# Experts stage: the first weight matrix of a slot loaded from memory by SyncE, not kept on chip and copied by ScalarE

### Which function is being tuned?

```python
xn = (xt - mu) * jax.lax.rsqrt(var + LN_EPS)
xe = xn[None, :, :] * ln_g[:, None, :] + ln_b[:, None, :]
h = jax.nn.gelu(jnp.einsum('end,edh->enh', xe, W1) + b1[:, None, :], approximate=False)
y = jnp.einsum('enh,ehd->end', h, W2) + b2[:, None, :]
y_tok = jnp.transpose(y, (1, 0, 2))
sel = jnp.take_along_axis(y_tok, top_idx[:, :, None], axis=1)
out = (weights[:, :, None] * sel).sum(axis=1)
```

### What does the change do?

`w1`, which held all experts' first matrices, is gone, and so is ScalarE's copy. SyncE first loads W2 and b2 of all experts as before, waits for the last of them, then runs the slots' loop itself: for each slot it reads the expert's number and loads that expert's W1 from memory into `w1_now`, once the hidden matmuls of two slots before have read the buffer. The semaphore `staged` becomes one for each buffer, counted by 16 for a transfer. The wait for `ready`, which ScalarE's copy held, now stands before the output matmuls on TensorE.

```diff
--- before.py
+++ after.py
@@ -2273,7 +2273,6 @@
 def stage_experts(nc, a, t):
     with ExitStack() as ctx:
         ident = sb(nc, ctx, "e_ident", [P, P])
-        w1 = sb(nc, ctx, "e_w1", [P, EXPERTS, H2 * HID])
         w2 = sb(nc, ctx, "e_w2", [P, EXPERTS, HC * D])
         b1 = sb(nc, ctx, "e_b1", [P, EXPERTS, HC])
         b2 = sb(nc, ctx, "e_b2", [P, EXPERTS, D])
@@ -2304,11 +2303,11 @@
         x_ps = ps(nc, ctx, "e_x_ps", [P, 512])
         h_ps = ps(nc, ctx, "e_h_ps", [P, 4, 512])
         y_ps = ps(nc, ctx, "e_y_ps", [P, 512])
-        w_ok, x_mm, x_ok, y_mm, y_ok, staged = sems(nc, ctx, "e", "w_ok x_mm x_ok y_mm y_ok staged")
+        w_ok, x_mm, x_ok, y_mm, y_ok = sems(nc, ctx, "e", "w_ok x_mm x_ok y_mm y_ok")
         consts, step_ok, pad_ok, padded, ready, meta_ok, weight_ok, wy_ok, at_ok, settled, added, token_ok = sems(
             nc, ctx, "e", "consts step_ok pad_ok padded ready meta_ok weight_ok wy_ok at_ok settled added token_ok")
         expert_in = sems(nc, ctx, "e", " ".join(f"expert_in{e}" for e in range(EXPERTS)))
-        rows_in, h_mm, biased, gelu_ok = (sems(nc, ctx, "e", f"{n}0 {n}1") for n in "rows_in h_mm biased gelu_ok".split())
+        rows_in, h_mm, biased, gelu_ok, staged = (sems(nc, ctx, "e", f"{n}0 {n}1") for n in "rows_in h_mm biased gelu_ok staged".split())
         TABLES = 13
         block = ctx.enter_context(nc.Block())
 
@@ -2348,14 +2347,24 @@
             sp.dma_start(ln[:], a["ffn_ln"]).then_inc(w_ok, 16)
             sp.dma_start(b1[:], a["ffn_b1"]).then_inc(w_ok, 16)
             for e in range(EXPERTS):
-                sp.dma_start(w1[:, e, :].rearrange("p (k n) -> p k n", k=H2), a["ffn_W1"][e].rearrange("(k p) n -> p k n", p=P)).then_inc(expert_in[e], 16)
                 sp.dma_start(w2[:, e, :].rearrange("p (k n) -> p k n", k=HC), a["ffn_W2"][e].rearrange("(k p) n -> p k n", p=P)).then_inc(expert_in[e], 16)
                 sp.dma_start(b2[:, e, :], a["ffn_b2"][e].unsqueeze(0).to_broadcast([P, D])).then_inc(expert_in[e], 16)
                 if e:
-                    sp.wait_ge(expert_in[e - 1], START + 48)
+                    sp.wait_ge(expert_in[e - 1], START + 32)
                     sp.sem_inc(ready, 1)
-            sp.wait_ge(expert_in[EXPERTS - 1], START + 48)
+            sp.wait_ge(expert_in[EXPERTS - 1], START + 32)
             sp.sem_inc(ready, 1)
+            sp.wait_ge(step_ok, START + TABLES)
+
+            def stage_w1(i, j):
+                q = j % 2
+                e = expert(sp, i, j)
+                if begun(i, j - 2):
+                    sp.wait_ge(h_mm[q], START + 2 * (i + j // 2))
+                sp.dma_start(w1_now[q][:].rearrange("p (k n) -> p k n", k=H2),
+                             a["ffn_W1"][e].rearrange("e (k p) n -> p (e k) n", p=P)).then_inc(staged[q], 16)
+
+            steps(sp, ((stage_w1, 1),))
             sp.wait_ge(added, 16 * XSLOTS)
 
         @block.gpsimd
@@ -2398,7 +2407,7 @@
                 def run(i, j):
                     q, u = j % 2, i + j // 2
                     if n == 0:
-                        pe.wait_ge(staged, START + 2 * i + j + 1)
+                        pe.wait_ge(staged[q], START + 16 * (u + 1))
                     pe.wait_ge(x_ok, START + 2 * (2 * i + j) + 2)
                     if begun(i, j - 2):
                         pe.wait_ge(biased[q], START + 2 * u + n - 1)
@@ -2412,7 +2421,9 @@
                 return run
 
             def output(i, j):
-                e = expert(pe, i, j)
+                no = expert_no(pe, i, j)
+                e = bass.ds(no, 1)
+                pe.wait_ge(ready, no + (START + 1))
                 pe.wait_ge(gelu_ok[j % 2], START + 2 * (i + j // 2) + 2)
                 pe.wait_ge(y_ok, START + 2 * i + j)
                 for c in range(HC):
@@ -2444,14 +2455,6 @@
                 first = act.value_load(slot_row[0:1, slot(i, j)], min_val=0, max_val=EXPERTS * REGION)
                 act.dma_start(rows[q][:], t["xd"][bass.ds(first, P), :]).then_inc(rows_in[q], 16)
 
-            def stage_w1(i, j):
-                q, s = j % 2, 2 * i + j
-                no = expert_no(act, i, j)
-                act.wait_ge(ready, no + (START + 1))
-                if begun(i, j - 2):
-                    act.wait_ge(h_mm[q], START + 2 * (i + j // 2))
-                nc.scalar.activation(w1_now[q][:], w1[:, bass.ds(no, 1), :].rearrange("p e n -> p (e n)"), ACT.Copy).then_inc(staged, 1)
-
             def gelu(n):
                 def run(i, j):
                     q = j % 2
@@ -2468,7 +2471,7 @@
                     act.wait_ge(added, 16 * (s - 1))
                 nc.scalar.activation(wy[q][:], y[q][:], ACT.Identity, scale=weight[:, slot(i, j)]).then_inc(wy_ok, 1)
 
-            steps(act, ((load, 2), (stage_w1, 1), (scale, -2), (gelu(0), 0), (gelu(1), 0)))
+            steps(act, ((load, 2), (scale, -2), (gelu(0), 0), (gelu(1), 0)))
 
         @block.vector
         def _(dve):
```

### Where does the old version spend its time?

One profiled execution on the slowest core, in us unless ns is written; L12 is line 12 of the kernel. 1 busy time (PEld: TensorE's weight loads), 2 busy tenths in 40 slices (PEclk: granted clock), 3 DMA queues, 4 the chain that ended last, 5 costly groups with the idle time before them and its releaser, 6 DMA issues. The chain is left out here.

```text
span 4037.6 us, 78545 instructions
## 1 busy us (share of the span) xinstructions
PE 3207.5 (79%) x19074; PEld 2332.4 (58%) x19075; DVE 2870.7 (71%) x5793; ACT 2182.0 (54%) x4332; POOL 1760.4 (44%) x1977
## 2 busy tenths in 40 slices
PE   7884237887878788777886388989888579999998
PEld 5664215555555455555554255555555379999998
DVE  5677839999999999899998367676676434444443
ACT  4555538777778788777884123323232134444444
POOL 0000637776767667676773133334333212222222
PEclk9896559999999999999998699999999789999999
DMA  2223134444544444455566421212211172222222
GB/s 85 73 92 121 64 80 121 124 122 121 129 122 117 120 122 123 115 124 123 126 107 103 134 55 46 69 41 74 57 54 47 35 215 37 37 37 37 37 37 30
DMA packets 382499, 354.55 MB, mean 88 GB/s; under 512 B 169284, under 2 KB 342982, under 8 KB 381941
## 3 DMA queue, kind: packets, MB, share of 16 engines
q1 hardware_dynamic: 296516, 173.90, 17.5%
q0 software_dynamic: 68944, 161.55, 17.0%
q10 hardware_dynamic: 16704, 15.45, 1.4%
HBM read 277.18 MB, written 73.61 MB: 87 GB/s over the span
## 5 line engine op out<-in xcount | busy, mean ns | idle before, releaser
L782 POOL DMA_INDIRECT g_got<-t_table,g_idx x896 | 996.9, 1113 | 265.6 <-issue 245.8
L926 PE MATMUL g_acc_ps<-g_got,g_sel 128*128 128x260 f32 x1792 | 476.1, 412 | 184.5 <-DVE g_got L1371 133.5
L926 PEld LDWEIGHTS g_acc_ps<-g_got,g_sel 128*128 128x128 f32 x1792 | 357.1, 204 | 298.0 <-issue 234.8
L1314 DVE TENSOR_TENSOR_SCAN m_h<-m_decay,m_state,m_drive 128x448 f32<-128x448 f32 x448 | 504.3, 1167 | 10.5 <-issue 3.5
L2408 PE MATMUL e_h_ps<-e_xT,e_w_now 128*128 128x128 f32 x3392 | 397.9, 276 | 0.0
L2408 PEld LDWEIGHTS e_h_ps<-e_xT,e_w_now 128*128 128x128 f32 x3392 | 389.1, 193 | 0.1
L2419 PE MATMUL e_y_ps<-e_w,e_hT 128*128 x1696 | 383.7, 380 | 0.8 <-DVE e_y L2537 0.8
L865 PE MATMUL m_y_ps<-m_hc,m_ident 128*128 128x448 f32 x896 | 377.2, 543 | 1.0 <-DVE m_hc L1322 1.0
L2419 PEld LDWEIGHTS e_y_ps<-e_w,e_hT 128*128 128x128 f32 x1696 | 314.7, 191 | 39.1 <-issue 1.2
L2453 ACT ACTIVATE e_w_now<-e_w 128x2048 f32 x106 | 202.6, 1911 | 222.3 <-issue 211.0
L1061 ACT ACTIVATE m_decay<-m_dt,m_a_neg 128x448 f32<-128x448 f32 x448 | 273.3, 659 | 52.0 <-DMA g_target<-in_targets 18.7
(11 more groups left out here) (445 smaller groups left out, 6775.3 us busy)
## 6 DMA issues: line engine op xcount, KB each, us to landing
g_target<-in_targets SPq DMA_DIRECT2D x448, 128.0 KB
e_w<-in_ffn_W SPq DMA_DIRECT2D x16, 1024.0 KB, 10.8
g_got<-t_table,g_idx POOLq DMA_INDIRECT x896
e_rows<-t_xd ACTq DMA_DIRECT2D x106, 130.0 KB, 2.2
g_idx<-in_edges SPq DMA_DIRECT2D x448, 2.0 KB
t_table<-p_tab SPq DMA_DIRECT2D x14, 462.0 KB, 4.5
p_x<-in_xT SPq DMA_DIRECT2D x14, 448.0 KB, 4.9
t_xnT<-p_xn SPq DMA_DIRECT2D x14, 448.0 KB, 2.6
```

The source lines that it names most:

```text
L782: nc.gpsimd.indirect_dma_start(out=got[:, q, m, :], out_offset=None, in_=t["table"], in_offset=bass.IndirectOffsetOnAxis(ap=idx[:, q, m, 0 ...
L926: last = nc.tensor.matmul(acc_ps[:, b, 0:D + HEADS], sel[:, s % 2, b * PAIR + m, :], got[:, q, b * PAIR + m, 0:D + HEADS], start=(m == 0), ...
L1314: nc.vector.tensor_tensor_scan(h_t[:, k, :], decay[s % 2][:, k, :], drive[:, k, :], state[:, k, s:s + 1], ALU.mult, ALU.add).then_inc(scan ...
```

### How long did it take before?

| | before |
|---|---|
| time, median of 3 runs (lowest to highest) | 4045.39 us (4036.61 to 4045.7) |
| profiled execution: time, span of its trace | 4039.45 us, 4037.6 us |
| TensorE (PE) matmuls busy | 3207.5 us, 79% |
| VectorE (DVE) busy | 2870.7 us, 71% |
| ScalarE (ACT) busy | 2182.0 us, 54% |
| of it the copies of W1, 106 | 202.6 us, 1911 ns each |
| GpSimd (POOL) busy | 1760.4 us, 44% |
| read from memory, written | 277.18 MB, 73.61 MB |

### What was predicted before the run?

The prediction took TensorE to bound the experts stage, so a first start 13 us later (W2 and b2 load 31 us, number and issue about 1 us, W1 landing 6.5 us) gave 4045 + 13 = 4058 us, range 4047 to 4078 us.

### Faster or slower?

New time over old: 1.003, so close to no change.

The changed kernel takes 4061.11 us (median of 8 runs, 4054.0 to 4064.68) beside 4047.26 us for the kernel before (median of 8): the ratio is 1.003, 95% interval 1.0017 to 1.0043, which is 7 to 17 us. The forecast was 4058 us with a range of 4047 to 4078 us, 13 us more than before; measured are 13.9 us more by the medians. A loss this small is classed as "same", the case to which the forecast gave 0.38; it had given 0.58 to "slower".

A forecast was written before the change was run, and what follows sets the result against it.

The forecast's parts named there:

- The sum of 13 us: Start of the experts stage: first hidden matmuls at 3267.5 to 3268 us instead of 3255.01 us, 13 us later.
- its largest term: SyncE's load of W2 and b2 before the first W1: 1152 of every 2176 KB of 58.4 us, 31 us.
- the next one: Landing of the first W1 after its issue: 6.5 us, the quickest W transfer seen before.
- 10.8 us of room: Steady state: a slot's W1 has two slots less the hidden matmuls, 14.5 - 3.7 us, to land; alone it takes 6.5 us.
- The scatter of the output as a threat: Steady state: W1 shares DMA engines with the scatter; if copies exceed 7.24 us a slot, up to 130 us longer.
- The strongest way to the other side: Ending not slower: W2 lands by 3254 us, a lone W1 in 5 us, start slips 5 us, time 4050 us.

### Why was the prediction right, and where a term was off?

- **The main cause: the first expert matmuls start later.** The change put the first fetch of W1 behind the load and the landing of every expert's W2 and b2. The hidden matmuls of slot 0 start 45.0 us after the stage begins instead of 29.3 us, 15.8 us later, and the last output matmuls are 15.9 us later: the delay is carried through unchanged. With the first W1 loads put ahead of the other experts' W2 the kernel took 4042.75 us, 0.9997 of the kernel before (0.998 to 1.0014), though it fetches 1 MB for every slot like the changed one; in its trace the last output matmuls come 18.7 us earlier than in the changed kernel. And the kernel before, made to wait for five experts instead of one, took 4056.52 us, 13.4 us more than before (ratio 1.0036, 1.0017 to 1.0054), without any other part of the change.
- **TensorE bounds the stage, so nothing makes up for the start, and ScalarE's 202.6 us of copies bring nothing.** The forecast said so from 500.00 us busy in a window of 500 us. It held: 3452 matmuls in that window in both kernels, and from slot 1's hidden matmuls to the last output matmuls 761.67 us before, 761.53 us after.
- **The sum of 13 us: its largest term was too small, the next one too large.** The forecast gave W2 and b2 their share of the bytes of the old load, 1152 of 2176 KB of 58.4 us, 31 us; they took 35.8 us. About one of the 5 us was a reading: SyncE waits 1.8 us for the seventh expert before it waits 6.6 us for the eighth, so the old load took 60.2 us, and its share is 31.9 us. Of the 4 us that are left, an estimate of 2 us goes to the slower part that stayed: W2 and b2 alone moved 333 GB/s, W1 alone 415 GB/s, and behind the first 3.9 us the whole load moved 326 GB/s instead of 345 GB/s (10.4 MB in 31.9 us, where 345 GB/s would give 30.1 us). The other 2 us or so fit what does not shrink with W1, the slow first 3.9 us (153 GB/s, 197 GB/s before) and the padding and rows that ScalarE's queue moves meanwhile; no run separates these. With all transfers issued at once the load took 35.4 us, so the waits between experts are not the reason. Against that, the first W1 landed in 4.95 us where 6.5 us was taken from the busiest stretch, and the number's reading and issue took 0.8 us where 1 us was assumed.
- **That the total came so near is partly luck.** With the terms as measured the sum is 15.7 us (3229.07 + 35.8 + 0.8 + 4.95 = 3270.7 us beside 3255.01 us), and the traces show 15.8 us from the stage's begin. The start is only 14.0 us later by the clock of the two traces, 3268.99 us beside 3255.01 us, because the stage began 1.8 us earlier in the changed kernel's; and the 13.9 us by the medians have an interval of 7 to 17 us. Of the classes the forecast held "slower" the likeliest, at 0.58, and the outcome is classed as "same".
- **W1's transfers in time.** Forecast was 10.8 us of room for each slot's W1; the transfers landed in 4.9 to 7.6 us, median 6.0 us, and TensorE waited for one exactly once, the first. The DMA page of the Trainium skill ("DMA: Bandwidth & Descriptors", section "Anatomy of one DMA — SWDGE (gpsimd) path") gives about 2.0 us plus the bytes at 436 GB/s, for transfers issued by GpSimd; 1 MB would be an estimate of 4.4 us. Here, issued by SyncE, the first W1 took 4.95 us with a second one right behind it, and the third, alone on its queue, 5.0 us: half a microsecond above that.
- **The scatter of the output as a threat, up to 130 us.** It did not come. GpSimd waited for its own scatter 23 times in the changed kernel, 110.8 us in all, instead of 4 times, 17.3 us, and loads of rows landed in 4.3 us instead of 2.2 us (medians). All of that stayed off TensorE's path: with W1's later loads cut to an eighth, which leaves out part of the computation, the kernel still took 4060.92 us, and GpSimd waited for its scatter once, 2.4 us.
- **The strongest way to the other side** was W2 landing by 3254 us, 25 us after the first issue, and the time at 4050 us. The forecast gives no working for it (half of its 58.4 us would be 29 us), and W2 and b2 took 35.8 us: 53% of the bytes took 59% of the time (35.8 of 60.2 us).

GpSimd's waits for its own scatter, kernel before and changed kernel (engine, line, waited for: us in total, times, longest), and the landing of the rows' loads in the same order show the neighbours' cost that stayed off the path:

```profile
POOL e_at L2378 <- DMA out_rows<-e_wy,e_at: 17.3, 4, 6.4
POOL e_at L2387 <- DMA out_rows<-e_wy,e_at: 110.8, 23, 5.2
...
DMA to landing us min/median/max: 1.9/2.2/6.8
DMA to landing us min/median/max: 3.3/4.3/6.5
```

### What carries over to other kernels?

When weights that were resident become weights that are fetched, look first at the first fetch: where it stands in its queue's program, and what that program waits for ahead of it. Where, as here, the compute engine is full in the steady state, a transfer that fits between two uses costs nothing and a removed copy gains nothing, so the whole price or gain is the fill, which passes through to the end nearly one for one (15.8 us at the start, 15.9 us at the end). And do not expect a load to shrink with its bytes: it keeps its slow beginning and its neighbours, and the bytes taken out may be those that moved fastest (53% of the bytes took 59% of the time).

### What did the runs show of the hardware?

- At a full DMA share (1.01 and 1.00), loads of 4 KB rows moved 415 GB/s and loads of 1 KB rows 333 GB/s, 20% less; the row length was not varied by itself. The Trainium skill ("DMA: Bandwidth & Descriptors", section "Why small descriptors are slow (HBM only)") names a fixed overhead of about 3 cycles beside one for each 32 bytes; for 1 KB that would be an estimate of 9%, and 2% for 4 KB. The measured gap is larger than that.
- 145 GB/s more traffic (181 beside 36 GB/s) did not slow TensorE's hidden matmuls: 276 ns each, in the mean, in both kernels.
- The first hidden matmuls started at a granted clock of 0.50 (1.2 GHz) after 20 us of idling and took 6.47 us for the 32, at 0.57 in the mean; those of the next slot took 3.74 us at full clock. In the kernel before the first ones took 5.51 us at 0.66, so the slow clock adds little to the loss: from the first to the second slot's hidden matmuls it is 6.53 us beside 6.21 us. The windows, changed kernel (the start, then all of the first ones), then kernel before:

```profile
3268.50:3271.00 2.50, 2.01 (x9) 2.01 (x10) 0.00 (x0) 0.00 (x0) 0.00 (x0) 0.50 0.92 369
3268.99:3275.46 6.47, 6.47 (x34) 6.47 (x35) 0.69 (x1) 0.63 (x1) 0.00 (x0) 0.57 0.28 115
...
3255.00:3260.50 5.50, 5.50 (x33) 5.32 (x32) 1.98 (x7) 3.79 (x3) 0.00 (x0) 0.66 1.07 373
```
